# VectorE's order inside the double slots of a fused attention kernel

## The diff under test

In each double slot VectorE no longer takes all four maxima in one piece: the second head of the second group comes after the inverse and the first output. The copy of `values(ua, 0)` moves ahead of the inverse of the first group's second head and of the sums. No instruction is added or left out, and no other engine's list changes.

```diff
-            def maxima(c):
+            def maxima(c, heads=range(NH)):
                 dve.wait_ge(s_ready, c + 1)
-                for g in range(NH):
+                for g in heads:
                     nc.vector.tensor_reduce(neg_max[:, c % 2, g, :],
...
                 if exists(ca):
                     maxima(ca)
                 if exists(cb):
-                    maxima(cb)
+                    maxima(cb, (0,))
                 if exists(ca):
                     inverse(ca, 0)
                 if exists(da):
                     output(da)
+                if exists(cb):
+                    maxima(cb, (1,))
                 if exists(db):
                     output(db)
                 wait(dve, offset_ready, span(s))
                 centre(s, QUERY)
+                values(ua, 0)
                 if exists(ca):
                     inverse(ca, 1)
                 if s > 0 and exists(s + SPAN + 2):
                     sums(s + SPAN + 2)
-                values(ua, 0)
                 if exists(cb):
                     inverse(cb, 0)
```

## The program it belongs to

```python
unary_weight = softmax(inputs @ unary_w.T + unary_b, axis=1)      # per head, over the 128 rows
query, key, value = (inputs @ w.T + b).reshape(bs * 2, -1, 64)     # three projections, two heads
mu_query, mu_key = query - query.mean(axis=1), key - key.mean(axis=1)
pair_weight = softmax(einsum('bnd,bmd->bnm', mu_query, mu_key) / sqrt(64), axis=2)
output = (unary_weight + pair_weight) @ value
output = output.reshape(bs, -1, 128) + inputs @ res_w.T + res_b    # inputs: (2048, 128, 128) f32
```

## Baseline

| | before |
|---|---|
| time, median of 3 runs | 417.25 us (417.21 to 417.79) |
| profiled execution, its own time | 415.81 us |
| its span, slowest core | 414.0 us |
| TensorE (PE) busy | 402.4 us (97%) |
| VectorE (DVE) busy | 359.0 us (87%) |
| ScalarE (ACT) busy | 297.2 us (72%) |
| GpSimd (POOL) busy | 300.6 us (73%) |
| chain of waits, PE / DVE share | 80% / 13% |
| DVE idle before maxima, for scores (L502 after L729) | 7.9 us, 23 times |
| DVE idle before the centre, for projections (L473 after L682) | 11.9 us, 41 times |

### Profiler output for the unedited kernel

One profiled execution on the slowest core, in us unless ns is written; L12 is line 12 of the kernel. 1 busy time (PEld: TensorE's weight loads), 2 busy tenths in 40 slices (PEclk: granted clock), 3 DMA queues, 4 the chain that ended last, 5 costly groups with the idle time before them and its releaser, 6 DMA issues.

```text
span 414.0 us, 13535 instructions; the slowest of 8 cores (411.5 to 414.0 us)
## 1 busy us (share of the span) xinstructions
PE 402.4 (97%) x4828; PEld 355.3 (86%) x4828; DVE 359.0 (87%) x818; ACT 297.2 (72%) x1342; POOL 300.6 (73%) x581
## 2 busy tenths in 40 slices
PE   8898899999999999999999999999999999999996
PEld 7787788888988899988998889989999889777786
DVE  1899889988899898989999888999899998777786
ACT  4936777666697766678776667976666886577894
POOL 4915887777977777787777788777778877566673
PEclk9999999999999999999999999999999999999999
DMA  7325566566576656568666556766565654555564
GB/s 181 125 92 139 154 176 178 151 177 151 174 199 187 196 147 169 149 178 207 185 169 177 159 159 178 204 181 192 144 171 158 181 153 129 139 149 154 141 191 154
DMA packets 105012, 68.26 MB, mean 165 GB/s; under 512 B 71921, under 2 KB 88562, under 8 KB 104946
## 3 DMA queue, kind: packets, MB, share of 16 engines
q1 hardware_dynamic: 104946, 67.40, 59.1%
HBM read 17.04 MB, written 16.78 MB: 82 GB/s over the span
## 4 chain that ended last, share of the span: by engine, by line
PE 80%; DVE 13%; ACT 4%; issue 1%; DMA 1%; SPq 0%; POOL 0%; DVEq 0%; POOLq 0%; ACTq 0%
PE t_banks L752 8%; PE o_bank L778 7%; PE s_banks L729 6%; PE qk_bank L680 6%; PE vru_banks L708 5%; PE s_banks L752 5%; PE vru_banks L778 5%; PE qk_bank L681 5%; PE vru_banks L710 5%; PE vru_banks L709 5%; PE qk_bank L682 5%; PE t_banks L729 4%; DVE neg_max L502 4%; DVE vr L489 3%; ACT attn L400 3%; PE s_banks L708 2%
## 5 line engine op out<-in xcount | busy, mean ns | idle before, releaser
L334 POOL TENSOR_SCALAR attn<-attn,row_inv,unary 128x128 f32<-128x128 f32 x504 | 218.1, 450 | 91.3 <-DVE row_inv L508 86.7
L400 ACT ACTIVATE attn<-s_banks,neg_max 128x128 f32<-128x128 f32 x256 | 90.2, 381 | 79.9 <-DVE neg_max L502 79.9
L323 POOL TENSOR_TENSOR x_lo<-x_in,x_hi 128x512 fp32r<-128x512 f32 x64 | 80.5, 1280 | 14.1 <-ACT x_hi L376 14.1
L473 DVE TENSOR_TENSOR qk<-qk_bank,offset 128x512 f32<-128x512 f32 x100 | 68.5, 685 | 14.9 <-PE qk_bank L682 11.9
L400 ACT ACTIVATE attn<-t_banks,neg_max 128x128 f32<-128x128 f32 x216 | 77.0, 429 | 0.5 <-DVE neg_max L502 0.5
L489 DVE TENSOR_TENSOR vr<-vru_banks,bvru 128x512 f32<-128x512 f32 x92 | 63.2, 687 | 6.4 <-PE vru_banks L710 5.1
L400 ACT ACTIVATION_READ_ACCUMULATOR attn<-t_banks,neg_max 128x1 f32 x216 | 58.2, 269 | 0.0
L708 PE MATMUL vru_banks<-wvru_hi,x_lo 128*128 128x258 f32 x184 | 54.2, 295 | 3.6 <-DVE u_logit L495 2.8
L400 ACT ACTIVATION_READ_ACCUMULATOR attn<-s_banks,neg_max 128x1 f32 x256 | 56.4, 220 | 0.0
L709 PE MATMUL vru_banks<-wvru_lo,x_hi 128*128 128x258 f32 x184 | 52.3, 284 | 0.0
L710 PE MATMUL vru_banks<-wvru_hi,x_hi 128*128 128x258 f32 x184 | 52.3, 284 | 0.0
(11 more groups left out here) (108 smaller groups left out, 867.8 us busy)
## 6 DMA issues: line engine op xcount, KB each, us to landing
x_in<-x SPq DMA_DIRECT2D x64, 256.0 KB, 3.8
qk<-qk SPq DMA_DIRECT2D x128, 128.0 KB, 2.8
out<-o_sb SPq DMA_DIRECT2D x64, 256.0 KB, 3.1
v<-vr SPq DMA_DIRECT2D x124, 128.0 KB, 3.4
v<-vr SPq DMA_DIRECT2D x8, 64.0 KB, 2.4
o_sb<-w_vru SPq DMA_DIRECT2D x1, 129.0 KB, 2.1
wqk<-w_qk SPq DMA_DIRECT2D x1, 128.0 KB, 5.1
o_sb<-b_vru SPq DMA_DIRECT2D x1, 1.0 KB
```

Of the source, the lines that this page charges most:

```text
L323: nc.gpsimd.tensor_tensor(x_lo[:, a % SPLIT_RING, :, :], x_in[:, a % X_RING, :, :], x_hi[:, a % SPLIT_RING, :, :].bitcast(F32), ALU.subtra ...
L334: last = nc.gpsimd.tensor_scalar(attn[:, c % ATTN_RING, g, b, :], attn[:, c % ATTN_RING, g, b, :], row_inv[:, c % ROW_RING, g, b:b + 1], u ...
L400: last = nc.scalar.activation(attn[:, c % ATTN_RING, g, b, :], score_banks(c)[:, g * BANK + b * N:g * BANK + (b + 1) * N], ACT.Exp, bias=n ...
L473: nc.vector.tensor_tensor(qk[:, s % QK_RING, which, :, 0:NH + 1:2, :].rearrange("p b g f -> p g b f"), project_bank(s, which)[:, :].rearra ...
```

## Measured

The kernel now needs 1.2% more time.

The change made the kernel slower: 421.7 us (median of 4 runs) against 417.23 us, a ratio of 1.0121 with a 95% interval of 1.0105 to 1.0137, so about 4.5 to 5 us. The forecast was 416.3 us.

The account below looks back on a forecast made before the run. TensorE, busy 97% of the span, was taken to bound the main loop; only its short waits for VectorE could be given back. 417.25 less 1.4, plus about 0.4, gave 416.3 us, range 414.8 to 418.0 us.

Parts of the forecast that it names:

- The step that failed: Inverse of the first group's second head, moved later: costs GpSimd nothing TensorE sees, its product being used only next double slot.
- The push of the next maxima: At j = 0, where VectorE also does token weights: idle time pushes next maxima back 0.1 to 0.2 us.
- The idle time before the first inverse: VectorE idles about 0.4 us where it had a maximum to do; in most double slots later idle time absorbs it.
- the way to a slower time that the prediction did name: VectorE's 0.4 us idle time unabsorbed in seven double slots after j = 0: plus 2.8, less 1.4, 418.7 us; slower: chance 0.18.
- The gain of the first output: Stop at j = 2, behind the first output: one maximum moved behind it gains 0.1 to 0.2 us at best.
- The stop at j = 4: TensorE's wait before the second value pair for the first's copy should vanish: 0.2 us in each of seven spans, 1.4 us.
- Up to 0.8 us: How far the first value copy comes forward, moved ahead of sums (0.66 us) and an inverse (0.15 us), less VectorE's earlier losses.
- the first term: 1.4 us less in the sum, from the vanished stop at j = 4 in seven spans.
- the second: About 0.4 us more in the sum, for the push of the next maxima at j = 0.

## Review

### Why the prediction was wrong

The prediction was 416.3 us, slightly faster; the measured 421.7 us is slower by 1.2%. The main cause of the outcome: the new order delays GpSimd by 0.94 us, and GpSimd's two input subtractions (2.51 us together) then cover all of `u_soft`, a VectorE multiplication that comes once per span of eight groups, which is held until they are done. It takes 1.95 us instead of 0.98 us, on the path, in six spans. When GpSimd was made to wait until `u_soft` was done, the changed kernel fell from 1.0121 to 0.9928 of the kernel before, and the span from 49.5 to 48.0 us.

- **The step that failed** was the claim that the later inverse "costs GpSimd nothing that TensorE sees, as its product is used only in the next double slot". It looked only at who uses GpSimd's results, and these were indeed in time. It left out that GpSimd's work can hold a VectorE instruction that it shares no data with. `u_soft` multiplies two SBUF tensors and ended 0.27 to 0.28 us behind the subtractions in all four kernels where they overlap, whatever its start, while VectorE's copies from PSUM beside them kept their 0.69 us. The Trainium skill, in its page "SBUF — State Buffer", section "Who interferes with whom", says that a VectorE instruction with two SBUF inputs contends with a GpSimd instruction that reads SBUF. Its section "SBUF: two separate sides" says that whichever of the two starts first keeps the ports that they share for its whole length, and that the other is fully blocked. The traces agree for these subtractions.
- **The push of the next maxima** by the double slot with the token weights was put at 0.1 to 0.2 us, from VectorE's idle time. From the last value copy (start) to the next maxima it was 1.76 us before and is 2.73 us after: 0.97 us more, all of it `u_soft`. The idle time before the first inverse was foreseen (0.4 us, measured 0.38 us) and pushed nothing, because VectorE again stood waiting for TensorE at the end of the double slot (0.22 us in both kernels). So the way to a slower time that the prediction did name, idle time that is not absorbed in seven double slots (418.7 us), is not what happened: with the subtractions kept behind `u_soft` the idle time was still 0.39 us, and the span was as short as in the old order.
- **The gain of the first output** was sized rightly. It starts 2.34 us behind the first maxima after, 2.48 us before: 0.14 us, for 0.1 to 0.2 forecast. The last exponential of the first head holds the inverse in front of it.
- **The stop at j = 4**, where TensorE's second value pair waits for the copy of the first in the third double slot of a span, vanished as forecast, but the 1.4 us that went with it did not come. The copy came 0.37 us earlier behind the double slot's first maxima (4.75 us for 5.12 us). "Up to 0.8 us" had added the lengths of two rows that overlap; from start to start they are 0.66 us. But the chain of waits of the kernel before has a second, smaller stop one instruction group later, and after the change that one has grown. Before:

```profile
240.77 0.33 PE vru_banks L708
...
242.40 0.23 PE s_banks L708
```

After:

```profile
244.19 0.12 PE vru_banks L710
...
245.61 0.08 issue
245.69 0.36 PE s_banks L710
```

TensorE writes its next values into the score banks, which ScalarE must have read first, and ScalarE's last copy out of them ends at 242.13 us before and 245.55 us after. From ScalarE's first exponential to that matmul it is 6.8 us in both (235.45 to 242.27, 238.88 to 245.69). Above the usual 0.12 us the two stops sum to 0.21 + 0.11 = 0.32 us before and to 0.08 + 0.24 = 0.32 us after. VectorE's stop was hidden behind ScalarE's, and taking it away only moved the wait. The three double slots of a span without `u_soft`, this one among them, last 35.91 us before and 35.94 us after. Only the copy's gain is lost by this: a copy that comes later than before does cost time (the last paragraph of this section).

So of the sum (1.4 us less, 0.4 us more) the first term was worth nothing, and the second was about 5 us, from a cause that the prediction did not have. Its 0.4 us had no source of its own either: in the prediction's words the push only cancels the gain of the first output, which the sum does not count. The cause could have been had from the profile before: `u_soft` works on 32x256 and took 0.98 us in the middle of the kernel and 0.46 us in its first and last span (0.41 us where the subtractions were kept apart). An instruction with two lengths for the same shape asks what runs beside it when it is long.

With the maxima split but the value copy left in its old place the kernel took 0.8% longer, with `u_soft` longer by only 0.1 us. Of the 0.7 us per span that this costs, 0.4 us lie in the three double slots without `u_soft` (36.32 us for 35.91 us), where the chain of waits names the later value copy. How the other 0.3 us divide between `u_soft` and the later copy stays open, as the split was not run with the subtractions kept apart.

### What to carry to other kernels

Before moving work between engines or in time, look for instructions whose length varies at one shape, and line their starts up with the other engines' timeline; a delay that is harmless by its data can cover another engine's instruction. Price a stop only up to the next stop of the same engine: where two engines release it one behind the other, removing the first can be worth nothing, as here. An added wait can gain: holding GpSimd back for a 0.41 us instruction made the kernel before 0.7% faster.

### What the runs showed of the hardware

The waiting VectorE instruction did not get in between GpSimd's two subtractions. After the change `u_soft` starts at 224.36 us; the timeline of GpSimd in narrow windows shows the two subtractions one by one:

```profile
223.52 1.28 POOL L323 TENSOR_TENSOR x_lo<-x_in,x_hi 128x512 fp32r<-128x512 f32 x1
...
224.75 1.28 POOL L323 TENSOR_TENSOR x_lo<-x_in,x_hi 128x512 fp32r<-128x512 f32 x1
```

`u_soft` was there 0.4 us before the first one ended, and ended at 226.31 us, behind the second. So the price was up to 1.54 us (1.95 less 0.41), more than one subtraction lasts.

Between GpSimd's shorter scalings it did get in. In the last span there are no subtractions, and `u_soft` meets a row of `tensor_scalar` instructions (L334, 0.45 us each). Before the change, in narrow windows again:

```profile
365.96 0.45 POOL L334 TENSOR_SCALAR attn<-attn,row_inv,unary 128x128 f32<-128x128 f32 x1
...
366.22 0.46 DVE L544 TENSOR_TENSOR u_soft<-u_exp,u_inv 32x256 f32<-32x256 f32 x1
...
366.39 0.61 POOL L334 TENSOR_SCALAR attn<-attn,row_inv,unary 128x128 f32<-128x128 f32 x1
```

`u_soft` ended at 366.68 us, 0.27 us behind the scaling that ran when it came, and the next scaling took 0.61 us instead of 0.45 us. This is so on every core of all six kernels (0.61 or 0.62 us). Why the subtractions leave no such place, and the scalings do, no run here shows.
